# Projecting two strips of the adjacency with one 512-column matmul, from the seventh strip on

**Trace summary.** The page is one execution under the profiler, slowest core; times in us unless marked ns, Lnnn a source line. Parts: engine busy times, 40 slices in busy tenths (PEclk is TensorE's granted clock), DMA queues, the critical chain, the costliest instruction groups (busy, mean ns, idle before and its releaser), DMA issues.

```text
span 390.0 us, 10754 instructions
## 1 busy us (share of the span) xinstructions
PE 377.3 (97%) x4510; PEld 202.8 (52%) x4510; DVE 275.4 (71%) x267; ACT 210.4 (54%) x415; POOL 153.3 (39%) x160
## 2 busy tenths in 40 slices
PE   7799999999999999999999999999999999999985
PEld 6665554545545364545545364545545364545354
DVE  5959753998777576877677577768777576877136
ACT  4825672966654729283654729283654728283032
POOL 3775642633623614606143350606143350615013
PEclk9999999999999999999999999999999999999999
DMA  7999999999999999999898989889898989100002
GB/s 236 351 349 349 348 348 349 349 349 347 348 348 348 348 349 348 321 291 322 257 329 285 312 295 317 291 281 320 261 326 283 314 297 314 36 0 2 2 29 109
DMA packets 106071, 107.79 MB, mean 276 GB/s; under 512 B 2376, under 2 KB 104776, under 8 KB 106056
## 3 DMA queue, kind: packets, MB, share of 16 engines
q1 hardware_dynamic: 105760, 107.55, 86.2%
q10 hardware_dynamic: 296, 0.02, 0.1%
HBM read 106.25 MB, written 1.31 MB: 276 GB/s over the span
## 4 chain that ended last, share of the span: by engine, by line
PE 91%; POOL 3%; DVE 3%; DMA 1%; ACT 1%; issue 0%; ACTq 0%; DVEq 0%; POOLq 0%
PE t_ps L656 42%; PE acc L674 36%; PE acc L686 9%; POOL resid L308 2%; POOL at L285 1%; DMA at<-in_L_gnn_diag_i_dram 1%; PE acc L646 1%; PE acc L735 1%; DVE at L482 1%; PE t_ps L735 1%; PE acc L742 0%; DVE a_in L575 0%; DVE at L481 0%; ACT e_sb L360 0%; DVE a_in L590 0%
## 5 line engine op out<-in xcount | busy, mean ns | idle before, releaser
L522 DVE STREAM_TRANSPOSE at<-a_in 128x1024 f32<-128x1024 f32 x160 | 184.4, 1209 | 44.2 <-issue 23.1
L280 POOL TENSOR_TENSOR moved<-a_in,zero_sb 32x512 f32<-32x512 f32 x114 | 117.5, 1031 | 188.2 <-DMA a_in<-in_adj_dram 181.0
L656 PE MATMUL t_ps<-a_in,e_sb 128*64 128x256 f32 x1600 | 177.2, 380 | 0.0
L656 PEld LDWEIGHTS t_ps<-a_in,e_sb 128*64 128x64 f32 x1600 | 113.1, 137 | 69.5 <-issue 14.5
L674 PE MATMUL acc<-at,t_rep 32*64 32x512 f32 x2560 | 142.7, 590 | 0.8 <-DVE t_rep L542 0.8
L389 ACT COPY moved<-a_in 32x512 f32<-32x512 f32 x190 | 116.9, 615 | 11.9 <-DMA a_in<-in_adj_dram 7.4
L674 PEld LDWEIGHTS acc<-at,t_rep 32*64 32x64 f32 x2560 | 54.6, 132 | 86.4 <-issue 85.0
L401 ACT COPY tT_q<-tT_sb 32x256 f32<-32x256 f32 x160 | 64.5, 403 | 19.1 <-DVE tT_sb L535 15.7
L394 ACT COPY tT_hi<-t_ps 64x256 f32<-64x256 f32 x20 | 7.4, 369 | 115.6 <-PE t_ps L656 115.6
L527 DVE STREAM_TRANSPOSE at_last<-moved 128x2048 f32<-128x2048 f32 x19 | 43.0, 2265 | 1.9 <-POOL moved L280 1.9
L535 DVE TENSOR_TENSOR tT_sb<-t_ps,tT_hi 64x512 f32<-64x512 f32 x20 | 13.6, 681 | 40.5 <-ACT tT_hi L394 40.5
(11 more groups left out here) (71 smaller groups left out, 93.2 us busy)
## 6 DMA issues: line engine op xcount, KB each, us to landing
a_in<-in_adj_dram SPq DMA_DIRECT2D x100, 1024.0 KB, 8.4
resid<-in_x_dram SPq DMA_DIRECT2D x5, 256.0 KB, 4.2
out_dram<-a_in SPq DMA_DIRECT2D x5, 256.0 KB, 2.0
at<-in_L_gnn_W_u_dram SPq DMA_DIRECT2D x2, 16.0 KB, 3.5
at<-in_L_gnn_W_i_dram SPq DMA_DIRECT2D x2, 16.0 KB, 3.3
at<-in_L_gnn_par_u_dram ACTq DMA_DIRECT2D x1, 0.0 KB
at<-in_L_gnn_par_i_dram ACTq DMA_DIRECT2D x1, 0.0 KB
at<-in_L_gnn_diag_u_dram ACTq DMA_DIRECT2D x1, 8.0 KB, 4.0
```

Of the source, the lines that this page charges most:

```text
L280: gp.tensor_tensor(dst, src, zero, ALU.subtract).then_inc(last_moved[b], 1)
L522: v.transpose(dst, src).then_inc(turned[b][g], TURN // 2)
L656: ins = t.matmul(t_ps[o:o + D, b, 0:W], e_sb[:, c * CHUNK + r, :], a_in[:, slot, r, :], start=(c == 0 and r < 2), stop=(c == CHUNKS - 1 an ...
```

**Starting point.**

- time, median of 3 runs: 391.74 us (391.71 to 393.05)
- the profiled execution: 392.05 us, span 390.0 us
- granted TensorE clock, mean: 0.999
- busy, share of the span: TensorE 97%, VectorE 71%, ScalarE 54%, GpSimd 39%
- HBM traffic: 106.25 MB read, 1.31 MB written

**Reference program.**

```python
h = jnp.maximum(_layernorm(x, axis=-1), 0.0)
u = par_u[0] * par_u[1] * (diag_u[:, None] * h[:2048] @ W_u) + h[:2048]
i = par_i[0] * par_i[1] * (diag_i[:, None] * h[2048:] @ W_i) + h[2048:]
e = jnp.concatenate([u, i], axis=0)
y = adj @ (adj.T @ e)
x + layernorm(y) * ln_gamma + ln_beta + h
```

**Change tried.** Strips 0 to 5 run as before. From strip 6 on (`WIDE` = 3, counted in pairs) the two strips of a pair are projected together: each matmul streams 256 columns of the even slot and 256 of the odd one, 512 to a matmul, into one PSUM bank, where the products stand side by side. The order of the work on TensorE within a pair becomes: wide projection of pair i, apply of the odd strip of pair i - 1, apply of the even strip of pair i (quadrants first, last chunk behind them). VectorE, ScalarE and SyncE follow: VectorE turns the even strip's chunks and then, behind the wide projection, both products, and the odd strip's chunks as the accumulation frees their buffer; SyncE waits for one set of semaphores for both slots.

```diff
+WIDE = 3
+        def tT_bank(b, wide):
+            return t_ps[:, 0, b * W:(b + 1) * W] if wide else t_ps[:, b, 0:W]
...
-                with sp.Fori(1, PAIRS) as i:
+                def load_pair(i, released_by):
                     for b in range(2):
                         for c in range(CHUNKS):
-                            sp.wait_ge(projected[b][c], i * TURN)
+                            sp.wait_ge(projected[released_by(b)][c], i * TURN)
                             if c < ROWS4:
                                 sp.wait_ge(turned[b][c], i * TURN)
                             else:
                                 sp.wait_ge(last_moved[b], i * TURN)
                             load(b, c, (i * 2 + b) * W)
+                with sp.Fori(1, WIDE + 1) as i:
+                    load_pair(i, lambda b: b)
+                with sp.Fori(WIDE + 1, PAIRS) as i:
+                    load_pair(i, lambda b: 0)
...
+                with act.Fori(WIDE, PAIRS) as i:
+                    move_last(i, 0, False)
+                    for b in range(2):
+                        copy_hi(i, b, wide=True)
+                        spread(i * 2 + b)
+                    move_last(i, 1, False)
...
+                with dve.Fori(WIDE, PAIRS) as i:
+                    dve.wait_ge(applied[0], i * TURN)
+                    for g in range(ROWS4):
+                        turn_chunk(i, 0, g)
+                    dve.wait_ge(last_applied[0], i * TURN)
+                    turn_last(i, 0)
+                    add_halves(i * 2, 0, wide=True)
+                    turn_t(i * 2, 0)
+                    add_halves(i * 2 + 1, 1, wide=True)
+                    dve.wait_ge(applied[1], i * TURN)
+                    turn_chunk(i, 1, 0)
+                    dve.wait_ge(last_applied[1], i * TURN)
+                    turn_t(i * 2 + 1, 1)
+                    for g in range(1, ROWS4):
+                        turn_chunk(i, 1, g)
+                    turn_last(i, 1)
...
+                def project_wide(i):
+                    pe.wait_ge(tT_made, i * 2)
+                    for c in range(CHUNKS):
+                        for b in range(2):
+                            pe.wait_ge(a_landed[b * CHUNKS + c], (i + 1) * TURN)
+                        for r in range(CHUNK):
+                            o = (r % 2) * D
+                            rows = a_in[:, c:2 * CHUNKS:CHUNKS, r, :]
+                            ins = t.matmul(t_ps[o:o + D, 0, :].rearrange("p (b w) -> p b w", b=2), e_sb[:, c * CHUNK + r, :], rows,
+                                           start=(c == 0 and r < 2), stop=(c == CHUNKS - 1 and r >= CHUNK - 2))
+                            if r >= CHUNK - 2:
+                                ins.then_inc(projected[0][c], TURN // 2)
...
-                with pe.Fori(1, PAIRS - 1) as i:
-                    project(i, 1)
-                    apply(i * 2, i, 0)
-                    project(i + 1, 0)
-                    apply(i * 2 + 1, i, 1)
-                project(PAIRS - 1, 1)
-                apply(STRIPS - 2, PAIRS - 1, 0)
+                project(1, 1)
+                apply(2, 1, 0)
+                project(2, 0)
+                apply(3, 1, 1)
+                project(2, 1)
+                apply(4, 2, 0)
+                with pe.Fori(WIDE, PAIRS) as i:
+                    project_wide(i)
+                    pe.wait_ge(t_made, i * 2)
+                    apply_last(i - 1, 1)
+                    apply_rows4(i - 1, 1)
+                    pe.wait_ge(t_made, i * 2 + 1)
+                    apply_rows4(i, 0)
+                    apply_last(i, 0)
```

More of the change, by code:

```diff
@@ L389, in move_last, with copy_hi @@
                         s.copy(dst, src).then_inc(last_moved[b], 1)
-                def copy_hi(i, b):
-                    act.wait_ge(projected[b][LAST], (i + 1) * TURN)
-                    s.copy(tT_hi[0:D, :], t_ps[D:P, b, 0:W]).then_inc(tT_hi_copied, 1)
+                def copy_hi(i, b, wide=False):
+                    act.wait_ge(projected[0 if wide else b][LAST], (i + 1) * TURN)
+                    s.copy(tT_hi[0:D, :], tT_bank(b, wide)[D:P, :]).then_inc(tT_hi_copied, 1)
                 def spread(st):
@@ L422, in _ @@
                 spread(1)
-                with act.Fori(1, PAIRS) as i:
+                with act.Fori(1, WIDE) as i:
                     for b in range(2):
                         strip(i, b)
+                with act.Fori(WIDE, PAIRS) as i:
[4 more added lines that the diff above has]
+                    move_last(i, 1, False)
                 def copy_yT(n):
@@ L527, in turn_last, with add_halves @@
                     v.transpose(dst, moved[:, b, :]).then_inc(last_turned[b], TURN)
-                def add_halves(st, b):
+                def add_halves(st, b, wide=False):
                     dve.wait_ge(tT_hi_copied, st + 1)
@@ L533, in twice @@
                         return t.unsqueeze(1).to_broadcast([D, 2, W])
-                    v.tensor_tensor(tT_sb[0:D, :, :], twice(t_ps[0:D, b, 0:W]), twice(tT_hi[0:D, :]), ALU.add)\
+                    v.tensor_tensor(tT_sb[0:D, :, :], twice(tT_bank(b, wide)[0:D, :]), twice(tT_hi[0:D, :]), ALU.add)\
                         .then_inc(tT_made, 1)
@@ L567, in _ @@
                 turn_t(1, 1)
-                with dve.Fori(1, PAIRS) as i:
+                with dve.Fori(1, WIDE) as i:
                     for b in range(2):
                         strip(i, b)
+                with dve.Fori(WIDE, PAIRS) as i:
[14 more added lines that the diff above has]
+                    turn_last(i, 1)
                 def copy_quadrant(a):
```

**Estimate beforehand.** The prediction took TensorE to bound the kernel where the change acts. From 391.74 us it took 2.1 us of seams over seven pairs, giving 389.6; it predicted 389.5 us, range 387.6 to 393.5, with chance 0.51 for faster.

**Effect.** The kernel now needs 1.1% more time.

| | before | after |
|---|---|---|
| time, median | 391.73 us (391.51 to 393.05, 4 runs) | 396.03 us (395.47 to 397.02, 4 runs) |
| the profiled execution | 392.05 us, span 390.0 us | 395.47 us, span 393.5 us |
| mean granted TensorE clock | 0.999 | 0.988 |

The ratio is 1.0106, with a 95% interval of 1.0089 to 1.0122: the change made the kernel slower by about 1%. The prediction was 389.5 us.

The account below looks back on a forecast made before the run.

Parts of the forecast that it names:

- TensorE bounds the kernel in the strips: In the stage of strips, TensorE was taken as the bound, with 91% of the span in the chain of waits.
- Fewer seams: On TensorE in the strips, seams per pair fall from 0.80 to 0.50 us, so 2.1 us go from seven pairs.
- the 0.19 us that was forecast: Quadrant matmuls on TensorE: one seam estimated at 0.19 us, which a wide pair pays once, in one long run.
- 0.105 was forecast: Projection matmuls on TensorE: one seam estimated at 0.105 us, which a wide pair pays once, with one projection.
- Loads in time, barely: Second strip's chunk: slot freed at 11.3 us, 6.6 us left for a load of median 8.4 us, expected barely in time.
- The next projection was put at 17.9 us: On TensorE, the next wide projection was to start at 17.9 us, leaving 6.6 us for the load.
- The other side that the prediction named: Loads for the wide projections land 1 us late in each of seven pairs, about 396.6 us; slower had chance 0.21.
- Nothing of it is hidden, since TensorE is the path.: On TensorE, the whole 2.1 us saved over seven pairs was to show in the kernel's time.
- The lag of VectorE: VectorE begins turning the old chunk about 9 us behind the projection (1.82 + 7.05); two 1.21 us transposes free its slot.

**Why the prediction was wrong.**

**The main cause.** The changed kernel took 396.03 us and not 391.73: it lost its gain, and more, in one place, behind the last projection. Four chunks of the odd strip of a pair can be turned on VectorE only when the previous odd strip has been applied to the quadrants, which the new order puts behind the wide projection. The fifth, the last chunk, has a buffer of its own that is free earlier, but VectorE's program turns it behind the four. In the loop the next wide projection (17.2 us) covers these turns. Behind the last pair none follows: TensorE needed the last strip's last chunk at 363.08 us, and VectorE had turned it at 366.61. TensorE waited 3.67 us, and the granted clock then showed 0.52 in 367 to 370 us (1.2 in place of 2.4 GHz), which cost another 1.64 us. With that one turn put ahead of the four chunks in the last pair alone, the wait and the slow matmuls were gone and the kernel took 389.06 us, 0.7% under the 392.05 us of the kernel before.

**TensorE bounds the kernel in the strips.** Right; the pairs stayed packed at 34.67 us, but for a single wait of 0.34 us for a load.

**Fewer seams (changes from one kind of matmul to another), 0.30 us from a pair, 2.1 us in all.** Right in kind, and too small: a pair went from 35.10 to 34.67 us, 0.43 us. The quadrants gave the 0.19 us that was forecast (13.91 against 2 x 7.05), the projection 0.19 where 0.105 was forecast (17.17 against 2 x 8.68; one run of 256-column matmuls took 17.26, so the seam gave 0.10 of it and the width 0.09, which had no term), the last chunks 0.05 where nothing was. Seven pairs come to 3.0 us, and 2.3 us of it arrived in the profiled run; one pair that waited for a load took 35.23 us, 0.56 more than the others. With 256-column matmuls in the new order a pair took 34.77 us: three quarters of the gain come from the order, not from the width.

**Loads in time, barely.** Right in outcome, and for the first of the odd strip's chunks in its timing: freed 11.3 us behind the projection was the forecast, 11.7 us the trace of the pair that waited. The next projection was put at 17.9 us, where its terms add up to 17.7; it came at 17.5. The load was mis-sized: it landed after 5.0 us and not 8.4, with the queue empty before it (0 GB/s). The one that came late was the second chunk, which had no term: freed 14.7 us behind the projection, it landed 6.6 us later and TensorE waited 0.34 us, in one of the seven pairs. The other side that the prediction named, 1 us late in every pair and 396.6 us, has nearly the measured time and the wrong cause.

**"Nothing of it is hidden, since TensorE is the path."** This is the step that failed. The lag of VectorE (turns that begin 9 us behind the projection) was worked out, but used for the release of slots alone; a wait at the end stood in the sum at nothing, as if there were always a next projection to hide the turns behind. The same numbers give the end: 8.87 us of applies until the buffer is free, eight transposes of 1.21 us, one of the product (0.67) and one of the last chunk (2.27) make 21.5 us behind the last projection, while TensorE is done with all else after 1.82 + 13.92 + 1.94 = 17.7. That is an estimated wait of 3.8 us, against 3.67 measured, and could have been read before the run.

**The clock was not in the sum.** From 20 us on TensorE had had no break longer than 0.83 us, at a granted clock of 1.00; behind the gap of 3.67 us the clock was 0.52. Fourteen transposes of the identity put into the gap, 1.75 us of work, left VectorE's end where it was, and the clock stayed at 1.00: the last stretch took 5.49 us and not 7.12. The Trainium skill, "TensorE: Matmul & The Clock Gate", Part 1, says that a throttled clock is the engine's default state and that activity releases it; the trace agrees, with 0.52 behind the gap and 0.94 again in 370 to 374 us.

**What stays open.** By the medians the loss is 4.3 us, by the profiled executions 3.4 us. In the four profiles with the new order the first wide projection started at 118.93 to 119.82 us (in the kernel before, that of strip 6 at 119.18); what moves the start-up wasn't tried. The low clock in 12 to 16 us of the changed kernel's profile is not the whole of it: with the new order and 256-column matmuls the clock was 1.00 there, and the projection started latest, at 119.82 us.

**What to carry to other kernels.**

When a loop's order is changed so that one engine's work hides behind the next iteration, work out the last iteration by itself: there the cover is missing, and the sum that shows a fit in the loop shows the wait at the end. A gap on TensorE is paid for twice where the clock falls behind it, so a term for a wait there should include the slow matmuls that follow. And where a change couples a wider instruction with a new order, price them apart: here the order gave 0.33 us a pair and the width 0.10.

**What the runs showed of the hardware.**

In this one place a little filler was enough in the profiled execution: with 1.75 us of matmuls and 2.00 us of idle time in place of 3.67 us of idle time, the granted clock stayed at 1.00, where it fell to 0.52 without them. Whether the filler's work or the shorter idle time did it, no run here separates. The transposes took 0.125 us each there, and 0.24 us in the first ten of the start-up (2.39 us), though the profile gives a granted clock of 1.00 for both; why is not shown.
